# Eight cores, four graph layers: the order of the first loads, and a wait in the middle of them

## The chip, the cores and the metric

The kernel runs on the 8 cores of one Trainium2 chip. Every core works alone on 16 of the 128 graphs; nothing is exchanged. The metric is the device time in microseconds of the slowest core. Three runs of the kernel before gave a median of 386.07 us (385.86 to 387.28).

## The reference

The input x holds 128 graphs of 64 nodes with 384 features, adj one 64 x 64 matrix per graph. Four graph layers follow each other; each one's output is added to x and normalised:

```python
x = _layernorm(x + _L0_gnn_ref(x, adj, ...))   # directed GCN, 2 sublayers
x = _layernorm(x + _L1_gnn_ref(x, adj, adj, ...))   # attention, 12 heads, bias from adj
x = _layernorm(x + _L2_gnn_ref(x, adj, ...))   # attention, 12 heads, masked by adj
x = _layernorm(x + _L3_gnn_ref(x, adj, ...))   # relational layer, 2 sublayers
```

Only the first sublayer of the first layer matters for this change:

```python
u = einsum('bid,bjd->bij', h, h) / temper
a = softmax(u);  delta = a * adjacency_matrix
attn = delta / (sum(delta) + 1e-10)
hl = h @ wl.T + b_l;  hs = h @ ws.T + b_s;  hr = h @ wr.T + b_r
ctx = (attn * upper) @ hl + diag(attn)[..., None] * hs + (attn * lower) @ hr
```

So it needs three 384 x 384 matrices (matrix 0 is wl, matrix 1 is wr, matrix 2 is ws), their three bias vectors, and, after the normalisation of ctx, two more vectors.

## The kernel before

**Tiles.** Two graphs of 64 nodes make one pair, which fills the 128 partitions. A core has 8 pairs, and the six sublayers are passes over these 8 pairs; item n is pair n % 8 of pass n // 8. The inputs of the pairs are called input 0 to input 7 here; each is a transfer of 192 KB into `normed`. A weight matrix is 576 KB, three chunks of 128 rows by 384 columns, and lands in one of three slots of `w_raw`.

**A product in three parts.** Matrices and transposed inputs are split into a high part (a copy to fp32r, by ScalarE) and a low part (the difference, by VectorE). TensorE computes high x high, low x high and high x low, for each of three chunks: nine matmuls of 128 x 384 (L486, function `three`). For item 0 it waits for the split of each chunk by itself.

**Order of the work.** Each engine has its own program, written out step by step. The first four steps of the first pass are by hand (`begin`): TensorE transposes input 0 (L520), multiplies it with itself (L581), applies matrix 0 to item 0 (`side(0, 0)`), transposes input 1 and the first delta (L544), multiplies input 1 with itself, applies matrix 0 to item 1, matrix 1 to item 0 (`side(0, 1)`), and so on; the first context product (L565) follows in step 2. ScalarE, in the same way: split input 0, split the three chunks of matrix 0 (`take_first_weights`, L848), exponentials of item 0, split input 1, copy a product, exponentials of item 1 (L868), split matrix 1, copy, split matrix 2. VectorE makes the low parts (L1052 of inputs, L1067 of weights), multiplies the exponentials by the edges (`mask`, L1082 and L1083), and adds the third bias (L1172). GpSimd adds the two other biases to the copied products (L1540), from the vectors.

**The queue of loads.** All loads are issued by SyncE (shown as SPq) in program order on one DMA queue, served by 16 DMA engines. An issue takes SyncE some tenths of a microsecond. Each load raises a semaphore of its own kind by 16 when all of it has landed: `first_in[c]` for the chunks of matrix 0, `weights_in[m]` for matrices 1 and 2, `x_loaded[t]`, `edges_loaded`, `first_vectors_in` for the three bias vectors, `last_vectors_in` for the other two. The vectors are 64-fold broadcasts, written twice (once for each half of the partitions). `load_edges(n)` for n of 2 and more first waits until VectorE has used the edges of item n - 2 (`delta_ready`), as there are two buffers. After the list of first loads SyncE goes on with the steps of the passes: matrix 3 and later, edges of item 4 and later.

Of the kernel before, what the change touches and what calls it, by code (L numbers as in the profile page):

```python
# [6 lines left out]
def four_graph_layers(nc, x, adj, adj_t, weights, vectors, qk_bias, beta, out):  # L7
# [55 lines left out]
    with ctx:  # L63
# [3 lines left out]
        def semaphore(name):  # L67
            return ctx.enter_context(nc.semaphore(name))
# [145 lines left out]
        weights_in = [semaphore(f"weights_in{k}") for k in range(RAW)]  # L214
# [135 lines left out]
        def over_steps(bodies):  # L350

            for step in range(BEGIN[-1] + RUN + LAG[REL]):
                for stage, body in enumerate(bodies):
                    s = step - BEGIN[stage]

                    def item(k, s=s, stage=stage):
                        return stage * RUN + s - k if 0 <= s - k < RUN else None
                    if 0 <= s < RUN + LAG[STAGES[stage]]:
                        body(s, item)
# [18 lines left out]
        @block.sync  # L378
        def _(sp):
            def load_x(t):  # L380
                sp.dma_start(normed[:, t], x_t[t]).then_inc(x_loaded[t], 16)

            def load_matrix(m):
                if m >= RAW:
                    sp.wait_ge(weights_lo, C * (m - RAW + 1))
                sp.dma_start(w_raw[:, m % RAW], weights[m]).then_inc(weights_in[m % RAW], 16)

            def load_vectors(p):
                if p >= 2:
                    sp.wait_ge(*fin_ready.upto((p - 1) * PAIRS - 1))  # L390
                first, rows = VECS[p]
                for h, half in enumerate(halves):
                    sp.dma_start(vec[half, p % 2, 0:rows], vectors[h, first:first + rows].partition_broadcast(N)
                                 ).then_inc(vectors_in, 16)

            def prefetch(stage, s):

                p, t = STAGES[stage][0] + s // PAIRS, s % PAIRS
                if s >= RUN or p + 1 == len(ALL):
                    return  # L400
                if t in LOAD_AT[p + 1]:
                    load_matrix(MATS[p + 1][0] + LOAD_AT[p + 1].index(t))
                if t == (5 if p in GRAPH else 7):
                    load_vectors(p + 1)

            def load_edges(n):

                t, b = n % PAIRS, n % 2
                for used in (addend_ready, delta_ready, umask_ready):
                    if used.has(n - 2):  # L410
                        sp.wait_ge(*used.upto(n - 2))
                sp.dma_start(edges[:, b], adj_c[t]).then_inc(edges_loaded.sems[b], 16)
                if n // PAIRS in REL:
                    sp.dma_start(edges_t[:, b], adj_t[t]).then_inc(edges_t_loaded.sems[b], 16)

            def spread_values(n):

                b = n % 2
                sp.wait_ge(*v_kept.upto(n))
                if mixed_ready.has(n - 2):  # L420
                    sp.wait_ge(*mixed_ready.upto(n - 2))
                for g in range(2):
                    for r in range(2):
                        sp.dma_start(v_in[halves[r], b, g, r].rearrange("p s x -> p (s x)"),
                                     v_kept_tile[halves[g], b, r].rearrange("p s x -> p (s x)")
                                     ).then_inc(v_spread.sems[b], 16)

            load_x(0)
            for c in range(C):
                sp.dma_start(w_raw[:, 0, c], weights[0][:, c]).then_inc(first_in[c], 16)  # L430
            load_x(1)
            load_edges(0)
            load_edges(1)
            load_matrix(1)
            load_matrix(2)
            load_x(2)
            for h, half in enumerate(halves):
                sp.dma_start(vec[half, 0, 0:3], vectors[h, 0:3].partition_broadcast(N)).then_inc(first_vectors_in, 16)
            load_edges(2)
            load_x(3)  # L440
            for h, half in enumerate(halves):
                sp.dma_start(vec[half, 0, 3:5], vectors[h, 3:5].partition_broadcast(N)).then_inc(last_vectors_in, 16)
            sp.dma_start(beta_col[:, :], beta.partition_broadcast(P)).then_inc(small_in, 16)
            sp.dma_start(bias_col[:, :, :], qk_bias).then_inc(small_in, 16)
            load_x(4)
            load_edges(3)
            for t in range(5, PAIRS):
                load_x(t)

            sp.wait_ge(v_tiles_set, 1)  # L450

            def digcn(s, item):
                if item(0) is not None and s >= 4:
                    load_edges(item(0))
                prefetch(0, s)

            def attention(s, item):
                if item(1) is not None:
                    load_edges(item(1))
                if item(3) is not None:  # L460
                    spread_values(item(3))
                prefetch(1, s)

            def relational(s, item):
                if item(2) is not None:
                    load_edges(item(2))
                n = item(LAG[REL])
                if n is not None and n // PAIRS == ALL[-1]:
                    sp.wait_ge(*fin_ready.upto(n))
                    sp.dma_start(out_t[n % PAIRS], normed[:, n % PAIRS]).then_inc(stored, 16)  # L470
                prefetch(2, s)

            over_steps((digcn, attention, relational))
            sp.wait_ge(stored, 16 * PAIRS)
# [1242 lines left out]
```

## Time and profile before

| | us |
|---|---|
| median of three runs | 386.07 (385.86 to 387.28) |
| the profiled execution, its own time | 387.16 |
| its span, core 0, the slowest | 385.4 |
| spans of all cores | 382.9 to 385.4 |
| TensorE busy | 357.6 (93% of the span) |
| VectorE, GpSimd, ScalarE busy | 265.6, 214.4, 210.0 |
| matmuls of line 486, six groups | 79.7 to 86.8 each |

The span goes from the first to the last instruction of a core; the execution's own time is 1.76 us longer than the longest span. Each core reads its own copy of the weights, and its landings differ from those of the others; so rows of two cores are shown below, core 0 with the longest span and core 6.

### The profile page before, as it was taken

To read this page: it belongs to the slowest core of one execution; us is meant where nothing else is said; L and a number is where in the kernel's file an instruction comes from. 1 tells how busy PE (TensorE), PEld (TensorE's weight loads), DVE (VectorE), ACT (ScalarE), POOL (GpSimd) and SP (SyncE) were. 2 spreads that over 40 slices of the span, in tenths; PEclk is the share of its full clock that TensorE was granted. 3 is DMA by queue.
4 is the path that set the end of the run, shared out by engine and by line. 5 is a ranking of instruction groups with operands and counts; after the bars stand their busy time and mean duration, and the time that the engine had idled before them with its cause. 6 is when DMAs were issued, how large, how long until landed. Compare 5 with 4: busy or idle time off the path is not lost.

```text
span 385.4 us, 9369 instructions; the slowest of 8 cores (382.9 to 385.4 us)
## 1 busy us (share of the span) xinstructions
PE 357.6 (93%) x3206; PEld 318.2 (83%) x3206; DVE 265.6 (69%) x738; ACT 210.0 (54%) x464; POOL 214.4 (56%) x413
## 2 busy tenths in 40 slices
PE   7898999999999889999999998988999999999960
PEld 4787898989899778999999997977899898989840
DVE  2558888889997877877776786554465664557584
ACT  3655585757663754545465755465555545363422
POOL 7045545466766532444455666666374554657775
PEclk9999999999999999999999999999999999999985
DMA  7971405222203113113121311423122000001102
GB/s 185 218 249 18 95 8 126 71 65 51 66 3 71 40 31 88 27 41 93 26 82 26 88 26 40 106 69 86 51 52 52 9 12 11 12 13 48 37 21 82
DMA packets 21119, 24.04 MB, mean 62 GB/s; under 512 B 11344, under 2 KB 18000, under 8 KB 21072
## 3 DMA queue, kind: packets, MB, share of 16 engines
q1 hardware_dynamic: 21072, 23.44, 23.7%
q8 instruction: 26, 0.43, 0.5%
q14 instruction: 21, 0.17, 0.2%
HBM read 18.62 MB, written 1.57 MB: 52 GB/s over the span
## 4 chain that ended last, share of the span: by engine, by line
PE 84%; ACT 3%; POOL 3%; DVE 3%; issue 3%; DMA 2%; SPq 1%; POOLq 0%; ACTq 0%; DVEq 0%
PE bank L486 59%; PE bank L520 4%; PE bank L565 3%; PE bank L766 3%; PE bank L680 3%; PE bank L697 3%; PE bank L569 3%; DMA w_raw<-in_weights 2%; PE bank L652 2%; PE bank L581 1%; ACT hidden_or_k L966 1%; ACT attn_work L930 1%; PE bank L544 1%; PE bank L713 1%; POOL zln L1497 1%
## 5 line engine op out<-in xcount | busy, mean ns | idle before, releaser
L486 PE MATMUL bank<-w_hi,xt_hi 128*128 128x384 f32 x240 | 86.8, 362 | 1.6 <-DVE w_lo L1067 1.4
L486 PE MATMUL bank<-xt_hi,w_hi 128*128 128x256 f32 x288 | 82.9, 288 | 0.0
L486 PE MATMUL bank<-w_hi,xt_lo 128*128 128x384 f32 x240 | 80.7, 336 | 0.0
L486 PE MATMUL bank<-w_lo,xt_hi 128*128 128x384 f32 x240 | 80.5, 336 | 0.0
L486 PE MATMUL bank<-xt_lo,w_hi 128*128 128x256 f32 x288 | 79.8, 277 | 0.0
L486 PE MATMUL bank<-xt_hi,w_lo 128*128 128x256 f32 x288 | 79.7, 277 | 0.0
L1052 DVE TENSOR_TENSOR xt_lo<-bank,xt_hi 128x384 fp32r<-128x384 f32 x48 | 26.6, 554 | 51.2 <-ACT whole_inputs L819 37.6
L486 PEld LDWEIGHTS bank<-xt_hi,w_hi 128*128 128x128 f32 x288 | 54.1, 188 | 3.2 <-issue 3.1
L1540 POOL TENSOR_TENSOR attn_work<-attn_work,vec 128x384 f32<-128x384 f32 x32 | 32.5, 1039 | 43.2 <-ACT attn_work L882 43.2
L486 PEld LDWEIGHTS bank<-xt_lo,w_hi 128*128 128x128 f32 x288 | 54.1, 188 | 0.0
L486 PEld LDWEIGHTS bank<-xt_hi,w_lo 128*128 128x128 f32 x288 | 54.1, 188 | 0.0
L486 PEld LDWEIGHTS bank<-w_hi,xt_hi 128*128 128x128 f32 x240 | 45.2, 188 | 5.4 <-DVE w_lo L1067 2.4
L486 PEld LDWEIGHTS bank<-w_lo,xt_hi 128*128 128x128 f32 x240 | 45.4, 189 | 0.0
L486 PEld LDWEIGHTS bank<-w_hi,xt_lo 128*128 128x128 f32 x240 | 45.1, 188 | 0.0
L1593 POOL TENSOR_TENSOR attn_work<-attn_work,top 128x384 f32<-128x384 f32 x32 | 26.6, 832 | 24.3 <-DVE top L1300 22.5
L882 ACT ACTIVATE attn_work<-bank 64x384 f32<-64x384 f32 x64 | 31.1, 485 | 11.6 <-PE bank L486 9.5
L939 ACT ACTIVATE attn_work<-attn_work 128x384 f32<-128x384 f32 x32 | 16.7, 524 | 33.9 <-POOL attn_work L1593 33.9
L1627 POOL TENSOR_TENSOR graph_work<-graph_work,vec 128x384 f32<-128x384 f32 x16 | 16.0, 1001 | 31.0 <-ACT graph_work L1028 31.0
L1494 POOL TENSOR_SCALAR zln<-zmv 128x1 f32<-128x1 f32 x32 | 8.3, 260 | 42.9 <-DVE zmv L1155 41.8
L854 ACT ACTIVATE normed<-z,zln 128x384 f32<-128x384 f32 x31 | 22.0, 710 | 17.2 <-POOL zln L1500 17.1
L814 ACT ACTIVATE xt_hi<-bank 128x384 fp32r<-128x384 f32 x48 | 23.5, 491 | 13.7 <-PE bank L520 13.2
L1060 DVE TENSOR_TENSOR w_lo<-w_raw,w_hi 128x384 fp32r<-128x384 f32 x48 | 27.4, 597 | 0.0
(138 smaller groups left out, 769.1 us busy)
## 6 DMA issues: line engine op xcount, KB each, us to landing
w_raw<-in_weights SPq DMA_DIRECT2D x18, 576.0 KB, 4.9
v_in<-v_kept_tile SPq DMA_DIRECT2D x64, 49.5 KB, 2.0
vec<-in_vectors SPq DMA_DIRECT2D x6, 288.0 KB, 4.7
normed<-in_x SPq DMA_DIRECT2D x8, 192.0 KB, 9.1
edges<-in_adj SPq DMA_DIRECT2D x48, 32.0 KB, 1.7
out<-normed SPq DMA_DIRECT2D x8, 192.0 KB, 1.9
vec<-in_vectors SPq DMA_DIRECT2D x2, 480.0 KB, 6.7
vec<-in_vectors SPq DMA_DIRECT2D x4, 192.0 KB, 5.9
```

The lines of the kernel that those rows point to most:

```text
L486: last = nc.tensor.matmul(outp, l(c), r(c), start=(c == 0 and k == 0), stop=(c == C - 1 and k == 2))
L520: last = nc.tensor.transpose(turned(n)[:, c * P:(c + 1) * P], source(n)[:, c * P:(c + 1) * P], ident[:, :])
L565: last = nc.tensor.matmul(bank[halves[g], ctx_bank(n), 0:D], delta2[:, b, halves[g]], values[:, b, g * D:(g + 1) * D], start=True, stop=True)
L814: nc.scalar.activation(xt_hi[:, n % 4].rearrange("p c i -> p (c i)"), turned(n), ACT.Copy).then_inc(xt_hi_ready.sem, 1)
L854: nc.scalar.activation(target(n), z_of(n), ACT.Identity, bias=zln[:, n % 2, 2:3], scale=zln[:, n % 2, 1:2]).then_inc(fin_ready.sem, 1)
L882: last = nc.scalar.activation(values[to, n % 2, g * D:(g + 1) * D], bank[halves[g], side_bank(n, m), 0:D], ACT.Copy)
L939: nc.scalar.activation(probs[:, 2 * first:2 * end], shifted[:, 2 * first:2 * end], ACT.Exp, scale=SCALE[n // PAIRS]).then_inc(probs_ready[ ...
L1052: nc.vector.tensor_tensor(xt_lo[:, n % 4].rearrange("p c i -> p (c i)"), turned(n), xt_hi[:, n % 4].rearrange("p c i -> p (c i)").bitcast( ...
L1060: nc.vector.tensor_tensor(w_lo[:, w, c], w_raw[:, m % RAW, c], w_hi[:, w, c].bitcast(fp32), ALU.subtract).then_inc(weights_lo, 1)
L1540: nc.gpsimd.tensor_tensor(both, both, vec[:, n // PAIRS % 2, g], ALU.add).then_inc(sides_kept[g].sem, 1)
L1593: nc.gpsimd.tensor_tensor(shifted[:, slots], scores[:, slots], top[:, n % 2, slots].unsqueeze(2).broadcast_to([P, count, N]), ALU.subtract ...
L1627: nc.gpsimd.tensor_tensor(lin_values[:, n % 2], lin_values[:, n % 2], vec[:, n // PAIRS % 2, 0], ALU.add).then_inc(lin_kept.sem, 1)
```

## The change

The list of first loads is written in another order, and one wait is put into it. Input 1 is issued after the second of the three chunks of matrix 0, so ahead of the third. The edges of item 1 are issued after matrix 1, and not ahead of it. After matrix 2 SyncE waits until matrix 1 has landed (`weights_in[1]`), and only then issues input 2, the bias vectors and all that follows.

```diff
             load_x(0)
             for c in range(C):
                 sp.dma_start(w_raw[:, 0, c], weights[0][:, c]).then_inc(first_in[c], 16)
-            load_x(1)
+                if c == 1:
+                    load_x(1)
             load_edges(0)
+            load_matrix(1)
             load_edges(1)
-            load_matrix(1)
             load_matrix(2)
+            sp.wait_ge(weights_in[1], 16)
             load_x(2)
```

The instructions of TensorE, ScalarE, VectorE and GpSimd stand in the same order as before. On SyncE the first place is the start of its program: `normed` is an input (the first row input 0, then 1, then 2), `w_raw` with 128x384 a chunk of matrix 0, with 128x1152 a whole matrix, `edges` the edges of items 0 and 1. Before:

```order
L381 DMA normed<-in_x 128x384
L430 DMA w_raw<-in_weights 128x384 x3
L381 DMA normed<-in_x 128x384
L412 DMA edges<-in_adj 128x64 x2
L386 DMA w_raw<-in_weights 128x1152 x2
L381 DMA normed<-in_x 128x384
```

And of the changed kernel:

```order
L381 DMA normed<-in_x 128x384
L430 DMA w_raw<-in_weights 128x384 x2
L381 DMA normed<-in_x 128x384
L430 DMA w_raw<-in_weights 128x384
L412 DMA edges<-in_adj 128x64
L386 DMA w_raw<-in_weights 128x1152
L412 DMA edges<-in_adj 128x64
L386 DMA w_raw<-in_weights 128x1152
L381 DMA normed<-in_x 128x384 [waits weights_in1]
```

The third chunk of matrix 0 and input 1 have changed places, as have the edges of item 1 and matrix 1, and input 2 now carries the wait.

The second place is what stands behind that wait on SyncE, up to input 4, in the changed kernel (`vec` with 64x1152 is a half of the bias vectors, with 64x768 a half of the other two; `normed` is input 2, 3, 4):

```order
L381 DMA normed<-in_x 128x384 [waits weights_in1]
L440 DMA vec<-in_vectors 64x1152 x2
L412 DMA edges<-in_adj 128x64 [waits delta_ready]
L381 DMA normed<-in_x 128x384
L444 DMA vec<-in_vectors 64x768 x2
L445 DMA beta_col<-in_beta 128x1
L446 DMA bias_col<-in_qk_bias 128x6
L381 DMA normed<-in_x 128x384
```

Before, the same instructions stand there in the same order, without the wait at the head.

## Rows read from the trace of the kernel before

**Rows 1.** The page, part 4: the chain that ended last, by engine, core 0
```profile
PE 84%; ACT 3%; POOL 3%; DVE 3%; issue 3%; DMA 2%; SPq 1%; POOLq 0%; ACTq 0%; DVEq 0%
```
**Rows 2.** Spans of the cores: us from first to last instruction, granted clock
```profile
core 0: 385.4 us, clock 0.983
...
core 6: 384.3 us, clock 0.987
```
**Rows 3.** Chain of waits, core 0, first 20 us: start us, us, what
```profile
4.07 9.46 DMA w_raw<-in_weights
```
**Rows 4.** Chain of waits, core 6, first 20 us
```profile
2.18 5.97 DMA w_raw<-in_weights
...
9.34 0.79 PE bank L486 x3
...
12.78 0.23 DVE graph_work L1082
```
**Rows 5.** Timeline, core 0, ScalarE and TensorE: start, us, instruction [idle before <-releaser]
```profile
8.38 0.53 ACT L848 ACTIVATE w_hi<-w_raw 128x384 fp32r<-128x384 f32 x1 [1.70 <-DMA w_raw<-in_weights]
...
12.78 0.18 ACT L868 ACTIVATION_READ_ACCUMULATOR graph_work<-graph_work,low 128x1 f32 x1
13.55 1.35 ACT L848 ACTIVATE w_hi<-w_raw 128x384 fp32r<-128x384 f32 x3 [0.59 <-DMA w_raw<-in_weights]
...
14.72 0.44 PE L486 MATMUL bank<-w_hi,xt_hi 128*128 128x384 f32 x1 [0.66 <-DVE w_lo L1067]
```
**Rows 6.** Timeline, core 6, TensorE, the same matmul
```profile
14.01 0.45 PE L486 MATMUL bank<-w_hi,xt_hi 128*128 128x384 f32 x1 [0.17 <-DVE w_lo L1067]
```
**Rows 7.** Timeline of SyncE, core 0: start and duration of each run of issues
```profile
2.65 0.43 SPq L381 DMA_DIRECT2D normed<-in_x  x1
...
4.07 0.91 SPq L386 DMA_DIRECT2D w_raw<-in_weights  x2
5.02 0.43 SPq L381 DMA_DIRECT2D normed<-in_x  x1
5.50 1.75 SPq L438 DMA_DIRECT2D vec<-in_vectors  x2
```
**Rows 8.** DMA view, core 0, issued near 2.6: KB, us to landing
```profile
w_raw<-in_weights SPq DMA_DIRECT2D x1, 192.0 KB, 6.2
normed<-in_x SPq DMA_DIRECT2D x1, 192.0 KB, 6.2
```
**Rows 9.** DMA view, core 6, issued at 2.65: input 1
```profile
normed<-in_x SPq DMA_DIRECT2D x1, 192.0 KB, 6.1
```
**Rows 10.** DMA view, core 0, from 0 to 13.55 us: what was moved
```profile
DMA packets 1523, 2.71 MB, mean 200 GB/s; under 512 B 443, under 2 KB 1205, under 8 KB 1523
```
**Rows 11.** DMA view, core 0: input 0, matrix 2, input 2, second half of vectors
```profile
normed<-in_x SPq DMA_DIRECT2D x1, 192.0 KB, 3.0
...
w_raw<-in_weights SPq DMA_DIRECT2D x1, 576.0 KB, 12.0
...
normed<-in_x SPq DMA_DIRECT2D x1, 192.0 KB, 12.3
...
vec<-in_vectors SPq DMA_DIRECT2D x1, 288.0 KB, 13.9
```
**Rows 12.** DMA view, core 0, from 12 to 20 us: what was moved
```profile
DMA packets 1321, 1.66 MB, mean 207 GB/s; under 512 B 637, under 2 KB 1083, under 8 KB 1321
```
**Rows 13.** Timeline, core 0: first use of later loads
```profile
18.08 0.49 PE L520 MATMUL bank<-ident,normed 128*128 128x128 f32 x3
...
20.66 1.02 POOL L1540 TENSOR_TENSOR attn_work<-attn_work,vec 128x384 f32<-128x384 f32 x1 [10.76 <-ACT attn_work L882]
...
21.42 0.34 DVE L1082 TENSOR_TENSOR graph_work<-graph_work,edges 128x64 f32<-128x64 f32 x1 [0.51 <-ACT graph_work L868]
...
23.80 0.49 PE L520 MATMUL bank<-ident,normed 128*128 128x128 f32 x3
...
36.75 0.51 ACT L840 ACTIVATE w_hi<-w_raw 128x384 fp32r<-128x384 f32 x1
```

## The prediction

> **What bounds the kernel now.** I read the page first: by the chain that ended last, 84% of the span is TensorE's own work and only 2% is time behind a DMA [rows 1]. The change touches nothing but SyncE's program of the first loads, so it can only move those 2% and the short waits that hang on them. Then the spans of the cores [rows 2]: core 0 has 385.4, core 6 has 384.3. Then the chain of waits of both over the first 20 us, and here the reader is to see that the cores are held by different loads. On core 0 the chain goes through matrix 1: issued at 4.07, 9.46 us under way, so landed at 13.53 [rows 3]. On core 6 it goes through the third chunk of matrix 0: issued at 2.18 and 5.97 under way, landed at 8.15, then the split, then TensorE at 9.34, and from there the work of item 1 (its mask at 12.78) up to matrix 1's first product [rows 4]. Last the timeline: which engine stands at each of these loads, and for how long [rows 5, 6]. From about 15 us on TensorE runs nearly without a gap, so a delay in the first 14 us is a delay of the whole core, one for one. Everything here is worth tenths of a microsecond.
>
> **The third chunk behind input 1: a loss.** The chunk is waited for at once: ScalarE stood idle for 1.70 until it came and started at 8.38 [rows 5]. Input 1 was not waited for. On core 0 it was issued at 2.65 and landed 6.2 later, at 8.85 [rows 7, 8]; TensorE wants it only after the third chunk's three matmuls, which start 1.17 after the split (8.17 is a start that the landing of 8.15 gives on core 6, TensorE follows at 9.34 [rows 4]), thus not before 9.5 on core 0. To have it earlier is worth nothing. The chunk takes input 1's place in the queue. On core 0 that is 8.85 in place of 8.38, +0.47 [rows 5, 8]. On core 6 input 1 landed at 2.65 + 6.1 = 8.75 [rows 9] against 8.15 for the chunk [rows 4], +0.60. What hangs on the chunk (its split, the exponentials of item 0 behind it on ScalarE, the product, then all of item 1) shifts by as much. The two loads are of the same size, 192 KB, so the bounds are 0 (the slowest of the 16 engines is no later with it) and 0.60; I take 0.47 for core 0 and 0.60 for core 6.
>
> **Matrix 1 ahead of the edges of item 1, and nothing behind matrix 2: a gain where matrix 1 is late.** On core 0 ScalarE was through with the exponentials of item 1 at 12.78 + 0.18 = 12.96 and began to split matrix 1 at 13.55, idle for 0.59; TensorE stood still for 0.66 before it [rows 5]. On core 6, where matrix 1 was there in time, TensorE still waits 0.17 at that place for the split itself [rows 6]. So at most 0.66 - 0.17 = 0.49 is to be had on core 0 and nothing on core 6. After the change ScalarE is ready at 12.96 + 0.47 = 13.43. If matrix 1 lands no earlier than now (13.53), 0.10 of waiting is left and core 0's product of matrix 1 starts where it does now; if it lands before 13.43, it starts at most 0.12 earlier. Core 0 comes out at -0.12 to 0. Core 6, which has no wait to give up, comes out at +0.60.
>
> Does the pause help matrix 1 at all? By 13.55 core 0 had moved 2.71 MB [rows 10]. What stands ahead of matrix 1 and the matrix itself are two inputs, matrix 0, two times 32 KB of edges and 576 KB, 1600 KB, so 1.64 MB. Over one MB that was issued later had gone through by then: some DMA engines run far ahead of the slowest, on which the landing depends. By the Trainium skill, page DMA: Bandwidth & Descriptors, section Queues, rings and completion order, each DMA engine takes the descriptors of one ring in their order, so on the slowest engine nothing issued later stands ahead of matrix 1, and holding it back would buy nothing; the sum by that rule is no help from the wait, by the other reading (the traffic of the fast engines slows the slow one) the landing comes earlier. No row parts the two, and on core 0 the answer is worth 0.12.
>
> **The edges of item 1 behind matrix 1.** They are now wanted at the mask of item 1, 12.78 on core 6 [rows 4], which becomes 13.38 with the shift. They follow matrix 1 at once, so they come just after it. Where matrix 1 is late, as on core 0, the mask and the four small instructions behind it, which take about as long as ScalarE's first split of 0.5, run beside that split. Cost 0, at most about 0.2 on a core where matrix 1 lands at 13.5.
>
> **What stands behind the wait.** SyncE now issues input 2 not at 5.02 but at about 13.6 on core 0, and behind it, with the durations of now, the vectors (0.43 later, for 1.75 [rows 7]), the edges of item 2 at about 15.9, input 3 at 16.3, then the last vectors and inputs 4 to 7, and matrices 3 and 4 near 21. All of these were in the queue early and landed late: input 2 took 12.3 from 5.02, so 17.3; the second half of the vectors took 13.9; matrix 2 took 12.0 from about 4.5 and landed at 16.5 [rows 7, 11]. That is time in the queue, as input 0 in an empty queue took 3.0 [rows 11]. For the new landings I go by bytes at 207 GB/s [rows 12]. From 13.6 on: input 2 and the vectors are 768 KB or 0.79 MB, 3.8 us, and if all of matrix 2 (0.59 MB) were still ahead, 6.7 us: 17.4 to 20.3. GpSimd wants the vectors at 20.66 [rows 13]. With edges 2 and input 3 the sum is 1.02 MB to 1.61 MB, 4.9 to 7.8 us, 18.5 to 21.4; the edges are wanted at 21.42 and input 3 at 23.80. Input 2 is wanted at 18.08. Its lower bound is 13.6 + 3.0 = 16.6; behind matrix 2's tail at 16.5 it keeps the 0.8 that it is behind now, 17.3; at worst it comes 3.0 after that tail, 19.5. I take 17.3, hidden. Matrix 3 is wanted at 36.75 and is issued near 20.5: hidden by far.
>
> **The sum.** Core 0: +0.47 - 0.49, about 0, so 385.4. Core 6: +0.60, so 384.9. The longest span stays core 0's: 387.16 for this execution, no change. But this execution is one with a late matrix 1, 1.1 above the median of 386.07. In the timed runs the slowest core is at times one that gains nothing. Between 0 and +0.60 I take +0.2: 386.3.
>
> **Rivals.** (a) Faster by relief. The slow DMA engine is slow because all load the memory at once; held-back loads bring matrices 1 and 2 early, and the chunk loses less than 0.47. For it speaks the MB that overtook matrix 1 [rows 10]; against it, the chunk landed before anything of the pause could act, as input 2 was issued only at 5.02 and stood behind 1.2 MB of matrices. With the chunk's loss at 0 and 0.49 gained: 385.6; 385.4 if matrix 2 helps as well.
>
> (b) Slower by the full swap. The slowest core of the timed runs is mostly one like core 6: +0.60, 386.7. For it: the slot is there on both cores looked at. Against it: the longest span here is of the other sort.
>
> (c) Slower, as the wait starves input 2. Place: TensorE's transposition of input 2 at 18.08; it decides when input 2 lands after 18.08 + shift. Price at worst 19.5 - 18.08 = 1.4, so 387.5. For it: 8.6 us of issuing time are given away, and on core 0 matrix 1 lands latest. Against it: the queue was full the whole time, so it lost nothing but its place in a line that is as short as before. By the Trainium skill, the same page, section Rules for kernel authors, a load is to be issued early and its semaphore waited for late, which speaks for (c); the rows agree only that input 2 spent its head start in the queue.
>
> (d) The vectors starve GpSimd. Needs a landing after 20.66 and after VectorE's own use; TensorE's first context is later still. Price under 1: 386.9.
>
> **How the numbers follow.** Likeliest, 386.3, with chance 0.50 and its own range 385.9 to 386.6; (a) 0.18; (b) 0.17; (c) 0.10; (d) 0.05. The range of 8 in 10 must take in the scatter of the runs (385.86 to 387.28) and (a) and (b): 385.3 to 387.4. A change under 0.5% (1.9 us) can't be told from none for this kernel. No case of mine reaches that: (a) ends at -0.7, (c) at +1.4, and (c) with the full swap at +2.0. So faster 0.03, same 0.92, slower 0.05.
>
> **What would show it.** In the profile after: the third chunk's split on ScalarE about 0.5 later on every core, TensorE's third group of matmuls too; input 1 landing earlier and used no earlier; matrix 1's split directly behind the exponentials of item 1, and TensorE's wait there 0.17 on all cores; input 2, the vectors and edges 2 with 3 to 6 us to landing in place of 10 to 14, and no wait of TensorE for a DMA at the transposition of input 2. I am wrong if the chunk does not come later, if the vectors or input 2 appear as what TensorE, VectorE or GpSimd wait for, or if the cores' spans fall or rise by more than 1 us.

## The result

The changed kernel took 387.98 us (median of 21 runs), the kernel before 386.42 us in the same comparison. The ratio is 1.0036, with a 95% interval of 1.0025 to 1.0047: slower by 0.36%, about 1.4 us. I had forecast 386.3, with a range from 385.3 to 387.4; the time is outside that range, on the slow side. The change is under the 0.5% that I had taken as the border of "same", but with so many runs it is told apart from none. Three of the 21 runs fell into a slower state of the chip, and the ratio and all counts below leave such runs out.

The profiled execution of the changed kernel is one of its best (386.54). Its spans:

```profile
core 0: 383.9 us, clock 0.985
core 1: 384.7 us, clock 0.987
core 2: 384.7 us, clock 0.981
...
core 6: 384.6 us, clock 0.987
```

Core 0 is shorter than before and core 6 longer [rows 2]. But the numbers that matter are in the comparison of many executions, since every execution lists the span and the mean granted TensorE clock of each of the 8 cores. I counted the core executions whose mean clock is 0.982 or less. The three batches of experiments below each ran the kernel before beside them, so there are 82 executions of it. A core execution is one core in one execution.

| kernel | executions | core executions with clock 0.982 or less | mean span of the rest, us | mean span of these, us |
|---|---|---|---|---|
| before, three batches | 82 | 33 of 656 (5%) | 383.6 | 385.0 to 385.4 |
| changed, first comparison | 18 | 37 of 144 (26%) | 384.18 | 385.76 |
| changed, once more | 6 | 16 of 48 (33%) | 384.13 | 385.59 |

Two things happened. The rest of the cores are about 0.55 us longer: that is about the loss I had worked out. And five times as many core executions have part of their time at a lower clock; these are about 1.5 us longer than the rest. With 8 cores and the slowest counted, the slowest core was one of these in 12 of 18 executions of the changed kernel, and in 22 of 82 of the kernel before.

The count is rough and too low. On every core of every profiled execution the clock is down at the very end as well, where TensorE has nothing left to do. Core 1 of the changed kernel: window, its length, busy time of TensorE and of four others, then the granted clock as a share of 2.4 GHz (here 1.00, 0.86, 0.50), and the DMA:

```profile
368.00:372.00 4.00, 2.00 (x10) 1.14 (x9) 3.50 (x15) 1.61 (x6) 2.46 (x6) 1.00 0.00 0
372.00:376.00 4.00, 0.88 (x2) 0.26 (x2) 3.83 (x11) 0.71 (x1) 3.36 (x8) 0.86 0.00 2
376.00:380.00 4.00, 0.00 (x0) 0.00 (x0) 3.41 (x8) 0.71 (x1) 3.40 (x7) 0.50 0.13 49
```

How early this begins differs, and with it the mean clock of a core without any other fall: 0.983 to 0.989. Of the 104 cores in the 13 profiled executions of this document, 19 have a fall near the start, seen in stretches of 2 or 4 us. 15 of the 19 have a mean of 0.982 or less, and none of the other 85 has. So the shares in the table are lower bounds, and the rest has some fallen cores in it.

### The profile page after: what moved, and what is told of

It reads as the page before. It is cut to its first block, busy times and chain, and to the rows that moved or that the text cites. A ratio compares the mean times of both kernels' runs of the same rounds, so it can differ in the third digit from the quotient of the medians.

```text
span 384.7 us, 9369 instructions; the slowest of 8 cores (383.6 to 384.7 us)
## 1 busy us (share of the span) xinstructions
PE 356.4 (93%) x3206; PEld 318.9 (83%) x3206; DVE 265.3 (69%) x738; ACT 209.7 (55%) x464; POOL 213.9 (56%) x413
## 4 chain that ended last, share of the span: by engine, by line
PE 86%; ACT 4%; POOL 3%; issue 3%; DVE 2%; DMA 2%; SPq 0%; POOLq 0%; ACTq 0%; DVEq 0%
PE bank L488 61%; PE bank L522 4%; PE bank L567 3%; PE bank L768 3%; PE bank L682 3%; PE bank L699 3%; PE bank L571 3%; PE bank L654 2%; PE bank L583 2%; DMA w_raw<-in_weights 2%; ACT hidden_or_k L968 1%; ACT attn_work L932 1%; PE bank L546 1%; POOL zln L1499 1%; PE bank L715 1%
## 5 line engine op out<-in xcount | busy, mean ns | idle before, releaser
L884 ACT ACTIVATE attn_work<-bank 64x384 f32<-64x384 f32 x64 | 31.0, 485 | 12.5 <-PE bank L488 10.4
L856 ACT ACTIVATE normed<-z,zln 128x384 f32<-128x384 f32 x31 | 22.0, 710 | 17.4 <-POOL zln L1502 17.3
```

Source lines behind the costliest of these rows:

```text
L856: nc.scalar.activation(target(n), z_of(n), ACT.Identity, bias=zln[:, n % 2, 2:3], scale=zln[:, n % 2, 1:2]).then_inc(fin_ready.sem, 1)
L884: last = nc.scalar.activation(values[to, n % 2, g * D:(g + 1) * D], bank[halves[g], side_bank(n, m), 0:D], ACT.Copy)
```

## The profile after

**The third chunk of matrix 0.** Timeline of the changed kernel, ScalarE on core 0, on core 2 and on core 6, start, duration, instruction and idle time ahead of it (line 850 is what was 848):

```profile
8.37 0.52 ACT L850 ACTIVATE w_hi<-w_raw 128x384 fp32r<-128x384 f32 x1 [1.12 <-DMA w_raw<-in_weights]
...
8.57 0.52 ACT L850 ACTIVATE w_hi<-w_raw 128x384 fp32r<-128x384 f32 x1 [1.85 <-DMA w_raw<-in_weights]
...
8.57 0.52 ACT L850 ACTIVATE w_hi<-w_raw 128x384 fp32r<-128x384 f32 x1 [1.43 <-DMA w_raw<-in_weights]
```

On core 0 the split starts where it did [rows 5], on core 6 0.40 later. The mean over the 8 cores of this start went from 7.80 (7.27 to 8.38) to 8.31 (7.96 to 8.57), +0.51.

**The clock.** Stretches of core 2 of the changed kernel: window, its length, busy time of PE, PEld, DVE, ACT and POOL, then the granted clock (a share of 2.4 GHz), DMA share, GB/s:

```profile
8.00:10.00 2.00, 0.63 (x4) 0.31 (x3) 0.84 (x5) 0.85 (x3) 1.53 (x8) 1.00 0.96 288
10.00:12.00 2.00, 1.15 (x11) 0.87 (x12) 0.79 (x5) 1.10 (x3) 0.00 (x0) 0.91 0.54 174
12.00:14.00 2.00, 2.00 (x16) 1.88 (x17) 1.04 (x7) 1.57 (x6) 0.00 (x0) 0.50 1.10 164
14.00:16.00 2.00, 2.00 (x10) 2.00 (x10) 1.64 (x6) 1.11 (x3) 0.00 (x0) 0.74 0.75 211
16.00:18.00 2.00, 2.00 (x14) 1.96 (x13) 0.71 (x3) 1.94 (x5) 0.00 (x0) 1.00 1.04 220
```

The sixth number after the length falls from 1.00 to 0.91 and 0.50, so to 1.2 GHz, and is back at 1.00 from 16 us on. In stretches of 0.2 us it is down from about 11.6 to 15.1. Up to 24 us no core of the profiled execution before has such a fall; its core 0, the one with the latest third chunk:

```profile
10.00:12.00 2.00, 1.15 (x18) 0.88 (x17) 0.79 (x4) 1.28 (x4) 0.00 (x0) 1.00 1.05 243
12.00:14.00 2.00, 1.98 (x17) 1.58 (x13) 1.08 (x9) 1.33 (x5) 0.00 (x0) 1.00 0.88 206
```

What TensorE did before the clock fell, and what it did then (core 2, the changed kernel):

```profile
9.74 0.44 PE L488 MATMUL bank<-w_hi,xt_hi 128*128 128x384 f32 x1 [1.37 <-DVE w_lo L1069]
...
11.83 0.91 PE L583 MATMUL bank<-graph_work 128*64 128x64 f32 x12 [0.85 <-ACT graph_work L821]
...
13.15 0.52 PE L488 MATMUL bank<-w_lo,xt_hi 128*128 128x384 f32 x1
...
15.25 0.33 PE L488 MATMUL bank<-w_hi,xt_lo 128*128 128x384 f32 x1
```

It stood still for 1.37 us before the third chunk, worked, and stood still again for 0.85 us for its copy of input 1. The product of input 1 with itself then took 0.91, and a 128 x 384 matmul 0.52 in place of 0.33. On core 1, where the clock held, the first delta's transposition starts at 10.68 and the second's at 16.08, 5.40 apart; on core 2 at 10.70 and 16.98, 6.28 apart. So this one fall cost 0.88 us by 17 us, less than the 1.5 us between the two groups of the table. The rest of that difference is that falls sit on cores whose third chunk is late, as the next paragraph shows.

```profile
10.68 0.27 PE L546 MATMUL bank<-ident,graph_work 128*128 128x128 f32 x1
...
16.08 0.27 PE L546 MATMUL bank<-ident,graph_work 128*128 128x128 f32 x1
...
10.70 0.27 PE L546 MATMUL bank<-ident,graph_work 128*128 128x128 f32 x1
...
16.98 0.27 PE L546 MATMUL bank<-ident,graph_work 128*128 128x128 f32 x1
```

**Where the falls sit.** Seven of the profiled executions are of kernels without an idle product (the two shown so far, and five of the experiments below); together they show 56 cores. On 33 of them the split of the third chunk starts before 8.5 us (at the latest at 8.38), and none has a fall near the start. On 23 it starts at 8.52 or later, and 18 of them have one. The start of the split thus tells where a fall can be, and the swap moves its mean from 7.80 to 8.31, towards that border. Leaving out the double dose below, ten cores that start between 8.5 and 8.9 us have a fall of the length of this one and a mean span of 385.5 us, four have none and 384.7: 0.8 us for a fall, near the 0.88 above.

**Matrix 1, and what stands behind the wait.** Core 0 of the changed kernel: TensorE at matrix 1's first matmul, SyncE at input 2 and the vectors, input 2's landing, GpSimd's first use of the vectors:

```profile
14.22 0.44 PE L488 MATMUL bank<-w_hi,xt_hi 128*128 128x384 f32 x1 [0.16 <-DVE w_lo L1069]
...
10.43 0.33 SPq L381 DMA_DIRECT2D normed<-in_x  x1
10.80 1.18 SPq L440 DMA_DIRECT2D vec<-in_vectors  x2
...
normed<-in_x SPq DMA_DIRECT2D x1, 192.0 KB, 2.9
...
20.16 1.01 POOL L1542 TENSOR_TENSOR attn_work<-attn_work,vec 128x384 f32<-128x384 f32 x1 [10.29 <-ACT attn_work L884]
```

The wait of 0.66 [rows 5] is 0.16, and this matmul starts 0.50 earlier than before, as the third chunk was not later on this core. SyncE went on at 10.43, so matrix 1 had landed by then, not at 13.53 [rows 3]. Input 2 needed 2.9 us and not 12.3 [rows 11] and was there at 13.3, long before its use. The vectors' first use is still released by ScalarE's copy and not by a load [rows 13].

## The experiments

Theory A was formed from these rows: the swap of input 1 and the third chunk makes TensorE stand still longer just before a gap that is there anyway, and this brings the clock down on some cores. Theory B: the wait and the loads behind it cost the time. Theory C: only the shift of 0.5 us. Each kernel's ratio is against the kernel before, on the same chip. "At the low clock" is the count from above, a mean of 0.982 or less, and "the others" are the core executions that are not in it. An idle product is a matmul whose result nobody reads, written to an unused bank.

**Only the swap.**

```diff
                 sp.dma_start(w_raw[:, 0, c], ...)
-            load_x(1)
+                if c == 1:
+                    load_x(1)
```

> Only input 1 ahead of the third chunk of matrix 0; no wait, edges of item 1 in their old place. Theory A (the third chunk comes 0.5 us later on every core, TensorE stands still longer, and on some cores its granted clock then falls to half for about 3.4 us): as slow as the whole change, ratio 1.002 to 1.005, and of its core executions about a quarter have a mean granted clock of 0.982 or less. Theory B (the wait and the late loads behind it cost the time): ratio 1.000 to 1.001. Theory C (only the 0.5 us shift, no clock): about 1.001.

Ratio 1.0033 (1.0021 to 1.0046); 17 of 72 core executions at the low clock (24%), the others 384.14 us. The whole loss is there without the wait. In its profiled execution the clock fell on five of the eight cores, of which the count finds two; core 7, from its stretches and ScalarE's timeline:

```profile
12.00:14.00 2.00, 2.00 (x17) 1.88 (x14) 1.26 (x10) 1.80 (x7) 0.00 (x0) 0.53 0.94 205
14.00:16.00 2.00, 2.00 (x9) 2.00 (x8) 1.39 (x3) 0.79 (x3) 0.00 (x0) 0.62 1.03 216
...
8.55 0.52 ACT L849 ACTIVATE w_hi<-w_raw 128x384 fp32r<-128x384 f32 x1 [1.08 <-DMA w_raw<-in_weights]
```

Theory B is out.

**Everything but the swap.**

Against the changed kernel:

```diff
                 sp.dma_start(w_raw[:, 0, c], ...)
-                if c == 1:
-                    load_x(1)
+            load_x(1)
             load_edges(0)
             load_matrix(1)
             load_edges(1)
             load_matrix(2)
             sp.wait_ge(weights_in[1], 16)
```

> The change without the swap: the three chunks first, then input 1; the wait and the place of the edges of item 1 as in the changed kernel. Theory A: ratio 0.998 to 1.001, the third chunk's split near 7.8 us on average, few core executions with a clock of 0.982 or less, as before. Theory B: ratio 1.002 to 1.005.

Ratio 1.0005 (0.9987 to 1.0023), the others 383.51. The shift is gone. 12 of 96 at the low clock (12%) is more than the 15 of 216 (7%) of the kernel before beside it, where few had been expected; with the kernel below that has only the wait it does not repeat. In the profiled execution the third chunk came late on three cores without any swap (splits at 8.68, 8.82 and 8.89), and the clock fell on two of them. Core 6:

```profile
8.82 0.52 ACT L849 ACTIVATE w_hi<-w_raw 128x384 fp32r<-128x384 f32 x1 [2.14 <-DMA w_raw<-in_weights]
...
12.00:14.00 2.00, 1.93 (x16) 1.81 (x16) 1.07 (x5) 1.62 (x6) 0.00 (x0) 0.54 0.77 140
```

So a fall goes with the late chunk, whatever made it late. Why it was late so often in this kernel is not shown.

**The changed kernel with one idle product** in the 0.85 us gap.

```diff
                         transpose_delta(0)
+                        nc.tensor.matmul(bank[:, 1, 0:192], y[:, 0, 0:P], y[:, 0, 0:192], start=True, stop=True)
                         own_product(1)
```

> The changed kernel with one idle product of 128 x 192 on TensorE (into an unused bank) between the transposition of the first delta and input 1's product with itself, where TensorE stands still for 0.85 us on every core. Theory A: the clock falls become rarer (under a tenth of core executions at 0.982 or less) and the ratio goes to 1.000 to 1.002, the bare shift of 0.5 us. Theory B or C: no change against the changed kernel, or up to 0.2 us slower.

Ratio 1.0022 (1.0011 to 1.0033), 9 of 96 at the low clock (9%), others 384.26. Fewer falls, as theory A has it, but not gone. The ratio is a little above what was expected. In the profiled execution the clock held on cores 1 and 3, with splits at 8.65 and 8.63, and still fell on core 5, whose third chunk came latest of all; there TensorE had been busy for 0.39 of the 2 us from 8 on:

```profile
8.00:10.00 2.00, 0.39 (x3) 0.07 (x1) 0.04 (x1) 0.60 (x2) 1.52 (x8) 1.00 0.96 233
10.00:12.00 2.00, 1.43 (x8) 1.39 (x9) 1.16 (x8) 0.53 (x3) 0.00 (x0) 0.89 0.46 178
12.00:14.00 2.00, 1.89 (x16) 1.27 (x16) 1.02 (x4) 1.57 (x5) 0.00 (x0) 0.50 0.70 216
```

**The changed kernel once more**, on the same chip as these.

> The changed kernel again, on the same chip as the three others, for comparison: ratio 1.002 to 1.005, a quarter of core executions at a clock of 0.982 or less.

Ratio 1.0043 (1.0028 to 1.0059), 16 of 48 at the low clock (33%), others 384.13.

**A double dose.** Inputs 1 and 2 both ahead of the third chunk, no wait, the rest of the order as in the kernel before. The diff shows the added lines only; the two loads are gone from their old places.

```diff
+                if c == 1:
+                    load_x(1)
+                    load_x(2)
```

> The kernel before with inputs 1 and 2 both ahead of the third chunk of matrix 0, no wait. A dose of the swap: the chunk gets two places of 192 KB later. Theory A: its split starts about 1.0 us later than before on average (near 8.8), the cores whose clock stays up are about 1.0 us longer (384.6), half or more of the core executions have a clock of 0.982 or less, ratio 1.005 to 1.010. Theory C (shift alone): ratio 1.003.

Ratio 1.0072 (1.0056 to 1.0088). The split of the third chunk started at 9.06 on average (8.69 to 9.51), 1.27 later than before. 23 of 32 core executions at the low clock (72%), the other nine 384.78, so 1.2 longer than before. Both parts grow with the dose. In the profiled execution the clock fell on seven cores, on six of them for about twice as long as on core 2 of the changed kernel. Core 4 is one of the three on which it fell at about 10 us, in the first stop or just behind it, and so before the second; there the fall did not wait for a second stop:

```profile
9.22 0.52 ACT L849 ACTIVATE w_hi<-w_raw 128x384 fp32r<-128x384 f32 x1 [1.83 <-DMA w_raw<-in_weights]
...
10.00:12.00 2.00, 1.61 (x6) 1.51 (x7) 0.92 (x7) 0.08 (x1) 0.00 (x0) 0.50 1.05 270
12.00:14.00 2.00, 1.25 (x15) 0.85 (x13) 0.85 (x2) 1.59 (x4) 0.00 (x0) 0.50 0.95 230
14.00:16.00 2.00, 2.00 (x12) 1.88 (x9) 1.18 (x9) 1.59 (x6) 0.00 (x0) 0.50 0.92 243
```

**Two idle products, in the changed kernel and in the kernel before.** One of 128 x 192 ahead of the wait for the third chunk, one of 128 x 288 in the gap.

```diff
+                    if splits == 0 and c == 2:
+                        nc.tensor.matmul(bank[:, 1, 0:192], y[:, 0, 0:P], y[:, 0, 0:192], start=True, stop=True)
                     if splits is not None:
                         pe.wait_ge(weights_lo, splits + c + 1)
...
+                        nc.tensor.matmul(bank[:, 1, 0:288], y[:, 0, 0:P], y[:, 0, 0:288], start=True, stop=True)
                         own_product(1)
```

> The changed kernel with two idle products on TensorE, 128 x 192 ahead of its wait for the third chunk and 128 x 288 ahead of input 1's product with itself. Theory A: under 3% of core executions at a clock of 0.982 or less, ratio 1.000 to 1.002, so the shift of 0.5 us alone is left. If the idle time of TensorE has nothing to do with the clock: ratio 1.003 to 1.005 and a quarter of them at the low clock.

> The kernel before with the same two idle products. Theory A: the rare clock falls of the kernel before (15 of 216 core executions) go too, ratio 0.997 to 1.000. Rival: the idle products delay the third chunk's matmuls where the chunk is early, ratio 1.000 to 1.002.

In the changed kernel: ratio 1.0015 (1.0007 to 1.0024), 0 of 88 at the low clock. In the kernel before: 1.0000 (0.9991 to 1.0009), 0 of 88. TensorE on core 1 of the first, where the third chunk is late:

```profile
8.59 0.49 PE L486 MATMUL bank<-y 128*128 128x192 f32 x2
10.26 0.44 PE L490 MATMUL bank<-w_hi,xt_hi 128*128 128x384 f32 x1 [1.19 <-DVE w_lo L1072]
...
11.33 0.65 PE L614 MATMUL bank<-y 128*128 128x288 f32 x2
12.34 0.34 PE L585 MATMUL bank<-graph_work 128*64 128x64 f32 x4 [0.36 <-ACT graph_work L824]
```

The 1.19 us of standing still is near the 1.37 of core 2 above, but there is work on both sides of it, and the clock held. In neither of the two profiled executions does any core have a fall near the start. These are the runs that split the loss: with the falls suppressed on both sides, the two kernels differ by 0.15%, 0.6 us, the shift. Without the idle products they differ by 0.36 and 0.43%, 1.4 to 1.7 us. The remaining 0.8 to 1.1 us are the clock. Both parts are differences of small differences: from the scatter of the executions I estimate 0.5 us for the shift, give or take 0.3, and 0.9 us for the clock, give or take 0.5. The products have a price of their own: the cores with the clock up are at 384.41 and 383.85, each about 0.2 longer than without them.

**Only the wait.**

```diff
             load_matrix(2)
+            sp.wait_ge(weights_in[1], 16)
             load_x(2)
```

> The kernel before with nothing but SyncE's wait for matrix 1 ahead of input 2. Theory A: the wait costs nothing and gives next to nothing, ratio 0.998 to 1.001, mean core span 383.5 to 383.8. If the held-back loads had a price of their own: over 1.001.

Ratio 0.9998 (0.9985 to 1.0012), 5 of 80 at the low clock (6%), others 383.47. The wait neither costs nor gives anything that can be measured.

**Can both be beaten?** Three kernels with the 128 x 288 product in the gap: the kernel before with it; the changed kernel without the swap and with it; and the same with a further 128 x 64 product ahead of the third chunk.

```diff
                         transpose_delta(0)
+                        nc.tensor.matmul(bank[:, 1, 0:288], y[:, 0, 0:P], y[:, 0, 0:288], start=True, stop=True)
                         own_product(1)
```

> The kernel before with one idle product only, 128 x 288 in the 0.85 us gap ahead of input 1's product with itself, none ahead of the third chunk. Theory A: it lies in a gap that is there on every core, so the cores whose clock stays up are as long as before (383.5 to 383.7), and clock falls stay at 1 to 5% of core executions; ratio 0.998 to 1.000. Rival (any idle product costs what the two together seemed to cost, 0.2 us): 1.000 to 1.001.

> The change without the swap (wait for matrix 1, edges of item 1 behind it) and with the idle product in the gap. Expected best: no late matrix 1 and few clock falls, ratio 0.997 to 0.999. If the wait is worth nothing: as the kernel before with the idle product alone.

> The same with a second, small idle product of 128 x 64 ahead of the third chunk. Theory A: clock falls under 2%, at a price of 0 to 0.1 us on cores with an early chunk; ratio 0.997 to 1.000.

Ratios 0.9990 (0.9976 to 1.0004), 0.9997 (0.9981 to 1.0013) and 0.9987 (0.9971 to 1.0003); at the low clock 0, 2 and 0 of 96; others 383.63, 383.62 and 383.68. The second, expected to be the best at 0.997 to 0.999, missed that. The product in the gap costs nothing that can be measured (383.63 against 383.65 in the kernel before), and there are few falls, where the kernel before beside them has 7 of 224. One core of the second shows the product at work: its split started at 9.34, later than on most cores that fell, and the clock held.

```profile
9.34 0.52 ACT L850 ACTIVATE w_hi<-w_raw 128x384 fp32r<-128x384 f32 x1 [2.66 <-DMA w_raw<-in_weights]
...
12.00:14.00 2.00, 1.61 (x18) 1.25 (x18) 0.91 (x5) 1.91 (x7) 0.00 (x0) 1.00 0.66 130
```

All three point to a gain of 0.03 to 0.13%, but each interval holds 1. No version is shown to be faster than the kernel before.

## Why the prediction was wrong

**What bounds the kernel.** Right in what it said of the two sorts of cores and of a delay in the first 14 us that passes to the end one for one: +0.51 at the split, +0.56 on the spans (384.41 against 383.85) where the two idle products kept the clock up in both kernels. It did not ask whether the granted clock would stay as it was.

**The third chunk behind input 1.** Right in sign and size. I had +0.47 and +0.60; the mean over 8 cores is +0.51. The core 0 of this one execution did not move, as single landings scatter by more than that.

**Matrix 1 and the pause.** Right that only a core with a late matrix 1 gains; the 0.66 became 0.16. I had core 0 starting this product 0 to 0.12 earlier; it was 0.50, as its third chunk did not come later in this execution. But I weighed it by the core 0 of one execution. With the cores counted over many executions the wait alone is worth nothing (0.9998), so a late matrix 1 decides the slowest core too rarely to pay for the swap. Whether the held-back loads help matrix 1 at all, I had left open. In four profiled executions without the wait and with input 2 behind matrix 2 (the kernel before, only the swap, and the kernel before with two products and with one), matrix 1 landed at 10.3 to 13.6, on 7 of 32 cores at 12.0 or later. In the eight with the wait, SyncE passed it at 9.8 to 11.9 on all 64 cores. The late landings are gone, and the wait alone, with the edges of item 1 in their old place, was enough for that in its profiled execution: 10.9 to 11.9, the latest on core 3:

```profile
11.91 0.33 SPq L381 DMA_DIRECT2D normed<-in_x  x1
```

With the edges behind matrix 1 as well, as in the changed kernel, it was 10.1 to 10.9. By the Trainium skill, page DMA: Bandwidth & Descriptors, section Queues, rings and completion order, descriptors of one ring are taken in their order; by that alone the pause would not have brought the landing forward, and these rows speak for an effect besides it. What it is, no run shows.

**The loads behind the wait.** Right: input 2 with 2.9 us to landing, the vectors in time, nobody waiting for them. I had SyncE going on at 13.6, it went on at 10.4, as matrix 1 was earlier. Rival (c) did not happen. The rule to issue a load early and wait for it late (Trainium skill, page DMA: Bandwidth & Descriptors, section Rules for kernel authors) had spoken for it; here input 2, issued 5.4 us later, landed 4 us earlier, at 13.3 in place of 17.3.

**The sum.** This is the step that failed. It added shift and gain and took +0.2 for the timed runs. Missing from it is a term that I did not have: the longer stop of TensorE at 9 us, followed by the fixed stop of 0.85 us, lowers the granted clock on a quarter of the core executions or more, against a twentieth or a little more before, and one of these is then most often the slowest of the eight. It is worth 0.8 to 1.1 of the 1.4 to 1.7 us, with the uncertainty given above. And the shift itself should have entered in full, +0.55, rival (b), as it is common to all cores: the maximum of eight scattered cores moves by the common shift, and not by that of the core which was longest in one profile. From the 386.42 of the same comparison, (b) alone gives 387.0. The forecast stood on the 386.07 of three runs, and 0.35 of its miss is only that. Nor did any of my rivals hold it: (b) had the right place and less than half the price.

**What could have been seen.** The profiled execution before has no such fall, and at least 5% of core executions had one before the change, invisible in this profile. The two stops stood in its trace, though, on core 0 as 0.76 us before the third chunk and 0.85 before input 1's product, and a change that makes one of them longer was reason to ask for the clock:

```profile
9.55 0.45 PE L486 MATMUL bank<-w_hi,xt_hi 128*128 128x384 f32 x1 [0.76 <-DVE w_lo L1067]
...
11.64 0.57 PE L581 MATMUL bank<-graph_work 128*64 128x64 f32 x12 [0.85 <-ACT graph_work L819]
```

## What to carry to other kernels

Of two loads in one queue, the one that an engine waits for at once goes first, even if the other is wanted only a microsecond later: a place in the queue of 192 KB was worth 0.51 us here on the mean of eight cores, and two places 1.27. A start-up delay of TensorE is not only its own length: look at the stops around it, as they can bring the clock down, and with eight cores the rare event on one core sets the time. To see that, count mean clocks over many executions, as one profile shows one draw, and check the count against the stretches of the profiles that there are: here it missed 4 of 19 falls.

## What the runs showed of the hardware

On core 2 of the changed kernel the granted clock was at 1.2 GHz from about 11.6 to 15.1 us; it fell in the second of two stops of TensorE, of 1.37 and 0.85 us, with 1.2 us of matmuls between them. In the double dose it fell on three cores at about 10 us, in the first stop or just behind it. No border in the length of the stops is shown: in the kernel with only the swap the clock fell on core 7 after a stop of 0.80 us before the third chunk, in the kernel before it held on core 0 after 0.76, and in the changed kernel's profiled execution core 6 split its third chunk at 8.57 just as core 2 did, and its clock stayed up. An idle product of 0.65 us in the second stop alone left 0 of 96 core executions at the low clock in the kernel before, where 7 of 224 beside it and 33 of 656 in all three batches were, at no price that could be measured; the difference in time is within the interval.
